# A spare matmul behind each of the 24 leading score tiles, and score banks taken in turn

## The diff under test

Behind each of the 16 tiles of `prepare` and the 8 of `start`, TensorE runs one more matmul, `hum`: 128 x 128 identity times 512 columns of the counts in bfloat16, into bank 5, which the attention's first `add_values` overwrites later. Nobody reads its result, and it raises no semaphore. The banks of the score tiles and of the turned score tiles are no longer chosen by the fewest fills, but in turn by the number of the tile.

```diff
         def plan_scores(hd):
             for i in range(NT):
-                plan.add(("s", hd, i), 0, 1, 7)
+                plan.add(("s", hd, i), (0, 1, 7)[(hd * NT + i) % 3])
...
             for t in range(NT):
                 for n in range(HG):
-                    plan.add(("sT", g * HG + n, t), 2, 3, 6)
+                    plan.add(("sT", g * HG + n, t), (2, 3, 6)[((g * NT + t) * HG + n) % 3])
...
                     for hd in range(HG):
                         for i in range(NT):
                             score(n, hd, i)
+                            hum(n)
                 yield
+
+            def hum(b):
+
+                f = opened(b, ("attn", 0))
+                pe.matmul(f.ap[:, :], ident_bf[:, :], cntT[:, 0, :], start=True, stop=True)
...
                     if n is not None:
                         for hd, i in some:
                             score(n, hd, i)
+                            hum(n)
```

## The program it belongs to

```python
b, nq, d = x_q.shape
q = (x_q @ W_q.T).reshape(b, nq, H, HD)          # H = 16 heads of HD = 16
c_kv = x_kv @ W_kv_down.T
c_sel = c_kv[jnp.arange(b)[:, None, None], indices]
kv = (c_sel @ W_kv_up.T).reshape(b, nq, K, 2, H, HD)
k = kv[:, :, :, 0]
v = kv[:, :, :, 1]
scores = jnp.einsum('bqhd,bqkhd->bqkh', q, k) * SCALE
attn = jax.nn.softmax(scores, axis=2)
out = jnp.einsum('bqkh,bqkhd->bqhd', attn, v).reshape(b, nq, d)
return out @ W_out.T
```

## Where the time went without the edit

| | |
|---|---|
| time, median of 3 runs (range) | 423.12 us (416.12 to 423.58) |
| time of the profiled execution | 418.5 us |
| its span, slowest core | 416.7 us |
| TensorE matmul busy | 332.9 us (80%) |
| VectorE busy | 297.2 us (71%) |
| ScalarE busy | 144.9 us (35%) |
| GpSimd busy | 70.0 us (17%) |
| 64 tiles of `maximum` (L818) | 43.8 us, 696 ns each |
| 64 tiles of `weigh` (L843) | 42.4 us, 684 ns each |
| 64 matmuls of `score` (L1053) | 40.8 us, 706 ns each |
| 64 matmuls of `score_turned` (L1066) | 39.1 us, 695 ns each |

### One profiled run, no edit

The page is one execution under the profiler, slowest core; times in us unless marked ns, Lnnn a source line. Parts: engine busy times, 40 slices in busy tenths (PEclk is TensorE's granted clock), DMA queues, the critical chain, the costliest instruction groups (busy, mean ns, idle before and its releaser), DMA issues. The chain is left out here.

```text
span 416.7 us, 4821 instructions; the slowest of 8 cores (411.4 to 416.7 us)
## 1 busy us (share of the span) xinstructions
PE 332.9 (80%) x1532; PEld 223.2 (54%) x1532; DVE 297.2 (71%) x888; ACT 144.9 (35%) x290; POOL 70.0 (17%) x88
## 2 busy tenths in 40 slices
PE   1685998878999879872999999698988578678913
PEld 0244776333333223251999955598987466455602
DVE  1999423879899976746596668848898877784462
ACT  1112154017353656210523333446564122464200
POOL 7212030000000000003054621117000001330020
PEclk9866668555555755556699999989999786955756
DMA  6703807800120200000615300594000000000000
GB/s 168 162 1 61 92 0 110 144 2 0 48 57 21 82 3 1 1 0 10 194 32 163 110 0 2 129 79 117 2 2 1 1 2 0 0 0 2 1 0 25
DMA packets 25473, 18.98 MB, mean 46 GB/s; under 512 B 7304, under 2 KB 23112, under 8 KB 25448
## 3 DMA queue, kind: packets, MB, share of 16 engines
q1 hardware_dynamic: 25448, 18.67, 21.4%
HBM read 15.13 MB, written 0.26 MB: 37 GB/s over the span
## 5 line engine op out<-in xcount | busy, mean ns | idle before, releaser
L843 DVE SCALAR_TENSOR_TENSOR probs<-e,cntT 128x512 f32<-128x512 f32 x64 | 42.4, 684 | 7.6 <-ACT e L620 7.6
L818 DVE CUSTOM_DVE_ANT_0 bank<-bank,mask 128x512 f32<-128x512 f32 x64 | 43.8, 696 | 4.8 <-PE bank L1053 4.8
L620 ACT ACTIVATE e<-bank 128x512 f32<-128x512 f32 x64 | 34.4, 597 | 26.1 <-PE bank L1066 24.0
L1053 PE MATMUL bank<-k_stack,q_stack 48*128 48x512 f32 x64 | 40.8, 706 | 2.7 <-DVE mx L818 2.7
L1066 PE MATMUL bank<-q_stack,k_stack 50*128 50x512 f32 x64 | 39.1, 695 | 3.3 <-ACT e L620 3.2
L1066 PEld LDWEIGHTS bank<-q_stack,k_stack 50*128 50x128 f32 x64 | 17.0, 292 | 34.1 <-issue 19.0
L1077 PE MATMUL bank<-probs,v 128*32 128x512 f32 x128 | 29.2, 1008 | 2.1 <-DVE probs L843 2.1
L1053 PEld LDWEIGHTS bank<-k_stack,q_stack 48*128 48x128 f32 x64 | 17.6, 294 | 16.5 <-DVE mx L818 12.0
L1821 PE MATMUL bank<-e_w_high,wqkv_high 128*128 128x256 f32 x64 | 19.3, 302 | 8.8 <-DVE wqkv_low L1646 8.8
L502 POOL TENSOR_TENSOR rstd<-ve,neg_half 128x2 f32<-128x2 f32 x2 | 1.5, 742 | 133.2 <-DVE ve L682 133.2
L1821 PE MATMUL bank<-wqkv_high,e_nT_high 128*128 128x384 f32 x64 | 22.7, 354 | 0.0
(11 more groups left out here) (370 smaller groups left out, 790.3 us busy)
## 6 DMA issues: line engine op xcount, KB each, us to landing
room<-in_L_ffn_w_dram SPq DMA_DIRECT2D x8, 512.0 KB, 4.2
q_stack<-wqkv_high SPq DMA_DIRECT2D x12, 128.0 KB, 5.0
k_stack<-wqkv_high SPq DMA_DIRECT2D x8, 128.0 KB, 5.8
room<-in_L_ffn_k_proj_dram SPq DMA_DIRECT2D x2, 512.0 KB, 6.3
m_fw_raw<-in_L_ffn_o_proj_dram SPq DMA_DIRECT2D x1, 1024.0 KB, 7.9
m_fw_raw<-in_L_attn_w2T_dram SPq DMA_DIRECT2D x1, 1024.0 KB
ft<-in_xT_dram SPq DMA_DIRECT2D x1, 512.0 KB, 4.4
x<-in_x_dram SPq DMA_DIRECT2D x1, 512.0 KB, 5.7
```

The lines of the kernel that those rows point to most:

```text
L620: act.activation(e[:, k % AHEAD, :], f.ap[:, :], ACT.Exp).then_inc(f.read, 1)
L818: dve.tensor_tensor_reduce(f.ap[:, :], f.ap[:, :], mask[:, i, :], 1.0, TINY, ALU.add, ALU.max, mx[:, i, hd:hd + 1]).then_inc(f.read, 1)
L843: dve.scalar_tensor_tensor(out=probs[:, k % (2 * HG), :], in0=e[:, k % AHEAD, :], scalar=1.0, in1=cntT[:, t, :], op0=ALU.min, op1=ALU.mult ...
L1053: pe.matmul(f.ap[:, :], stack["q"][g][0:3 * HD, hd % HG, i * P:(i + 1) * P], stack["k"][g][0:3 * HD, hd % HG, :], start=True, stop=True).t ...
```

## On the chip

Run time went up by 2.7%.

The changed kernel is slower: 432.14 us median of 6 runs (426.12 to 435.68) against 418.78 us (416.12 to 423.58), a ratio of 1.027 with a 95% interval of 1.021 to 1.033. Three of the six runs after lie over 1.5% above the fastest of them and count as a slower state; the ratio leaves such runs out on both sides, and the medians do not. By the ratio the loss is 11.3 us.

The account below looks back on a forecast made before the run. The hand-over of two banks was taken to bound the leading score tiles. About 3.4 us, less the first tiles' half-clock loss, plus 1 to 2 us, made about 4 us (1%); forecast 417 us, range 409 to 424.

Parts of the forecast that it names:

- Two banks bound the leading tiles at 0.82 us, a third brings VectorE's 0.65 us.: First twenty score tiles: with a third bank VectorE need not wait, if TensorE keeps up; about 20 x 0.17 = 3.4 us.
- A spare matmul of 512 columns costs 0.42 us at half clock, 0.84 us a tile.: Leading score tiles: a spare matmul costs as much as a score matmul, so at half clock no better than before.
- At full clock the two take 0.42 us, under VectorE's 0.65 us.: Leading score tiles: score and spare matmul together should take half of 0.84 us at full clock, so VectorE sets the pace.
- The clock rises within the stretch.: Leading score tiles: spare matmuls make a gapless stretch over 128 rows, lifting the clock some microseconds into the stage.
- 1 to 2 us from the turned tiles' third bank and the clock in the loop.: First sixteen turned tiles get a third bank and full clock lasts into the attention loop: about 1 to 2 us gained.
- The way to be slower: the clock stays at half and the switches of weights add about 2 us.: Leading stage: 24 tiles each take 0.84 us or more with weight switches, spare matmuls add about 2 us, giving 425 us.

## Review

### Why the prediction was wrong

The prediction was 417 us, from a third bank for the leading tiles and a clock that the spare matmuls would lift. Its terms add up to about 4 us, while 417 lies 6 us below the 423.12 us known then; the sum and the forecast do not quite fit each other. The kernel became 2.7% slower (medians of all runs 432.14 and 418.78 us).

**The main cause** is the price of the spare matmul. A leading tile takes 1.26 us with it and took 0.82 us before. The stretch of the 24 leading tiles grew from 20.2 to 31.6 us on every core, and with the spare matmuls left out and the new bank order kept it is 17.1 us. Each spare matmul works over 128 rows between score matmuls over 48, and at both switches the next weight load waits until the matmul ahead has streamed: 0.28 + 0.43 + 0.10 + 0.43 = 1.24 us at half clock. With the spare matmul cut to 48 rows, same type and columns, a tile takes 0.88 us and the stretch 20.6 us; in fp32r a tile takes 0.85 us over 48 rows and 1.45 us over 128. The rows decide, not the type. With the spares gathered four behind four scores, four spares in a row take 1.82 us, one load and four times 0.43 us, so it is the switch between 48 and 128 rows that costs, and not the 128 rows. The Trainium skill (TensorEngine Tiling (Array Packing), Key Properties) has a rule of this form: "Changing tiling mode (not just tile) drains the TensorE". The 0.44 us of idle loader ahead of each load would agree with it, if the switch from 48 to 128 rows is such a change of mode; no run here shows the mode.

Step by step:

- *Two banks bound the leading tiles at 0.82 us, a third brings VectorE's 0.65 us.* Right for the stretch. With the banks alone in turn VectorE starts a tile every 0.65 us, and the stretch is 3.1 us shorter; 3.4 us were predicted. In the kernel's time no gain was shown (419.5 against 420.38 us).
- *A spare matmul of 512 columns costs 0.42 us at half clock, 0.84 us a tile.* This is the step that failed. The 0.42 us was read from two matmuls over 50 and 48 rows that follow each other in the attention loop, whose loads overlap; between 48 and 128 rows the spare adds its 0.43 us and both loads, 0.10 and 0.28 us. A tile measured 1.26 us. The trace before already had this price in the attention loop, where matmuls over 128 rows follow a score over 48, and their load stands 0.72 us behind the score's (97.58 to 98.30):

```profile
97.58 0.28 PEld L1053 LDWEIGHTS bank<-k_stack,q_stack 48*128 48x128 f32 x1
97.58 0.79 PE L1053 MATMUL bank<-k_stack,q_stack 48*128 48x512 f32 x1
...
98.30 0.20 PEld L1077 LDWEIGHTS bank<-probs,v 128*32 128x32 f32 x8 [0.44 <-issue]
```

- *At full clock the two take 0.42 us, under VectorE's 0.65 us.* Wrong for the same reason. With the clock up, a score and one such spare took 0.76 us. Against 0.82 us before, 24 tiles would gain 1.4 us, less than the 3.1 us that the bank order brings there alone.
- *The clock rises within the stretch.* Wrong. It stayed at 0.50 for 30 us in which TensorE was busy nearly all the time, and so it did with spares over 48 rows that left no gap. With four spares over 128 rows behind each tile, the first of them at 73.3 us, it rose between 76 and 78 us on the slowest core; there such matmuls take 1.7 of each 2.54 us, in the change 0.43 of 1.26 us. With the 24 spares gathered in blocks it rose late in the stretch on six of eight cores. The stretch that the forecast of a rise was read from, at 60 to 64 us of the trace before, held nothing but matmuls over 128 rows; the change puts one over 48 rows between every two of them. What made the difference stays open. The Trainium skill (TensorE: Matmul & The Clock Gate, Part 1) has it that "the default state is throttled, and activity releases the throttle"; here a TensorE that was busy 97 to 100% of the time by its records, 30 us long, did not get it released.
- *1 to 2 us from the turned tiles' third bank and the clock in the loop.* The size is about right, the cause is not shown. The mean loop of the eight cores fell from 85.6 to 84.4 us. With the banks alone in turn it was 86.1 us, and the clock was at half when the loop began, so neither of the two reasons is borne out; a single execution's loops range over 4 us.
- *The way to be slower: the clock stays at half and the switches of weights add about 2 us.* The right mechanism at a fifth of its size: 11.4 us. It counted a tile at 0.84 us, 0.02 us above before, and so left about 1.5 us for 24 pairs of switches, which cost 0.38 us a pair in the two loads alone, 9.1 us in all.

### What to carry to other kernels

A filler matmul is not free even where its load hides: over the same 48 rows as its neighbours it took 0.43 us of TensorE, and the 24 leading tiles took 20.6 us with it and 17.1 us without. Between matmuls of another kind, here 128 rows beside 48, both weight loads around it come out into the open as well, and a tile that took 0.65 us without a filler took 1.26 us. If such a filler is wanted, gather it: the same 24 in blocks took 1.05 us a tile in place of 1.26. Before a matmul's distance is borrowed from another place in the trace, compare the rows of both pairs, and look for a pair with the rows that the change will have. Price the stage at both clocks too: here a tile with its filler took 0.76 us even at full clock, above the 0.65 us of the new bank order alone.

### What the runs showed of the hardware

- Weight loads ran beside the matmul ahead between matmuls over 48 and 50 rows (0.42 us apart), over 48 and 48 (0.43 us) and over 128 and 128 (0.43 us), and did not between 48 and 128. Where between 50 and 128 rows this begins was not run.
- TensorE streamed back to back over 48 rows from 72 to 84 us with no gap and kept the granted clock of 0.50. With four matmuls over 128 rows for each one over 48 it had 0.77 in the window from 76 to 78 us, and 1.00 from there to 100 us. Whether the rows alone make the difference was not isolated: in the attention loop before, the clock also rose on some cores, as to 0.89 in the window from 124 to 126 us, behind a mix of both kinds.
- The weight loads do not halve with the stream: from half to full clock the score's load went from 0.28 to 0.18 us and the spare's stayed at 0.10 us. So a score and its spare took 1.26 us at half clock and 0.76 us at full, where half would be 0.63 us.
- The cores of one execution differ in where the attention loop meets the full clock. A core before whose clock was up three times (around 127, 148 and 174 us) had a loop of 84.6 us; one where it was up once, around 143 us, had 88.5 us. That 4 us is as large as the gain that was sought.
